# From one layer to the next: own rows by the matrix engine, and another order around the norm

**Profile.** How to read it: one execution, slowest core, us unless ns; L and a number is a source line. 1 busy time by engine, 2 the same in 40 slices (tenths; PEclk the granted TensorE clock), 3 DMA queues, 4 the chain that set the end, 5 groups by cost and what they waited for, 6 DMA issues and landing times. The chain is left out here.

```text
span 371.7 us, 7277 instructions; the slowest of 8 cores (366.5 to 371.7 us)
## 1 busy us (share of the span) xinstructions
PE 315.0 (85%) x2735; PEld 208.4 (56%) x2735; DVE 296.0 (80%) x642; ACT 212.0 (57%) x368; POOL 192.0 (52%) x116
## 2 busy tenths in 40 slices
PE   5835489898699888999887999698899969999994
PEld 1421125455245445556355788486687757777883
DVE  5497966999989956887869789999997963889854
ACT  4463384595547567654447768466688733554321
POOL 7336456487539547551517654346567850767000
PEclk9995558999689999999989999899999989999998
DMA  7666660000000302110131313112224322441000
GB/s 199 199 170 209 175 236 2 2 4 0 2 1 8 106 28 89 61 58 0 30 122 58 115 57 115 58 57 90 90 93 157 100 90 90 142 160 60 2 2 28
DMA packets 15919, 30.36 MB, mean 82 GB/s; under 512 B 2137, under 2 KB 11227, under 8 KB 15884
## 3 DMA queue, kind: packets, MB, share of 16 engines
q1 hardware_dynamic: 15884, 29.89, 25.9%
HBM read 28.02 MB, written 1.84 MB: 80 GB/s over the span
## 5 line engine op out<-in xcount | busy, mean ns | idle before, releaser
L86 PE MATMUL bank<-s_xT,b_wffn 128*128 128x512 f16 x192 | 51.5, 411 | 4.8 <-DVE b_g L990 4.8
L539 POOL TENSOR_TENSOR b_pT<-b_ex,b_pT 128x1280 f16<-128x1280 f32 x16 | 43.2, 2701 | 15.0 <-ACT b_pT L389 15.0
L1253 POOL TENSOR_TENSOR a_pn<-a_ex,a_pn 128x768 f16<-128x768 f32 x16 | 26.4, 1651 | 45.9 <-DVE a_pn L1536 45.9
L1135 POOL TENSOR_TENSOR s_w<-s_stage_pieces,s_w 128x1600 f16<-128x1600 f32 (+2 forms) x13 | 39.4, 3033 | 16.9 <-ACT s_w L1126 16.5
L802 ACT ACTIVATE b_ex<-bank 128x512 f32<-128x512 f32 (+1 forms) x48 | 21.8, 526 | 30.7 <-PE bank L599 28.5
L377 POOL TENSOR_TENSOR b_hT<-b_gp,b_hT 128x512 f16<-128x512 f32 x15 | 21.2, 1411 | 31.0 <-ACT b_hT L808 31.0
L86 PE MATMUL bank<-s_xo,s_w 128*128 128x256 f16 x300 | 35.2, 273 | 0.0
L86 PEld LDWEIGHTS bank<-s_xT,b_wffn 128*128 128x128 f16 x192 | 17.9, 103 | 25.9 <-DVE b_g L990 5.7
L86 PEld LDWEIGHTS bank<-s_xo,s_w 128*128 128x128 f16 x300 | 29.2, 98 | 3.8 <-issue 0.4
L891 DVE CUSTOM_DVE_ANT_0 b_masked<-bank,b_causal 128x512 bf16<-128x512 f32 (+1 forms) x64 | 27.2, 484 | 3.0 <-PE bank L569 3.0
L86 PE MATMUL bank<-b_wdown,b_hT 128*128 128x256 f16 x192 | 24.1, 276 | 3.8 <-POOL b_hT L377 3.5
(11 more groups left out here) (228 smaller groups left out, 763.8 us busy)
## 6 DMA issues: line engine op xcount, KB each, us to landing
s_stage_pieces<-in_w SPq DMA_DIRECT2D x8, 800.0 KB, 4.4
fp_codes<-in_codes SPq DMA_DIRECT2D x6, 512.0 KB, 8.2
fp_scales<-in_scales SPq DMA_DIRECT2D x6, 512.0 KB, 9.3
s_stage_pieces<-in_w SPq DMA_DIRECT2D x4, 768.0 KB, 4.8
b_stage<-in_wqk SPq DMA_DIRECT2D x4, 512.0 KB, 4.2
s_stage_pieces<-in_wo SPq DMA_DIRECT2D x4, 512.0 KB, 3.5
s_stage_pieces<-in_wqk SPq DMA_DIRECT2D x4, 512.0 KB, 3.3
qk_stacks<-b_raw SPq DMA_DIRECT2D x12, 128.0 KB
```

What stands on the lines that cost most here:

```text
L86: mm = pe.matmul(out, lhs[c][a], rhs[c][b], start=start and c == 0 and i == 0, stop=stop and c == n - 1 and i == 2, skip_group_check=True)
L539: pool.tensor_tensor(pT[:, h % 2, 1, :], ex[:, h % 2, :], pT[:, h % 2, 0, :], ALU.subtract).then_inc(p_lo, 1)
L1135: eng.tensor_tensor(lo, full, hi, ALU.subtract).then_inc(self.lo_done, 1)
L1253: pool.tensor_tensor(pn[:, n % 2, 1, :], ex[:, n % 2, :], pn[:, n % 2, 0, :], ALU.subtract).then_inc(pn_lo, 1)
```

**Starting point.**

| What | Value |
|---|---|
| Median of 3 runs | 375.62 us (374.11 to 375.9) |
| The profiled execution | 373.47 us, span 371.7 us |
| Spans of the eight cores | 366.5 to 371.7 us |
| PE / DVE / ACT / POOL busy | 85% / 80% / 57% / 52% |
| Mean granted TensorE clock, cores | 0.927 to 0.939 |
| End of layer one (last own instruction to the meeting) | about 181.7 us from the start |
| First exponential of layer two | 191.5 us from the start |

**Task.**

```python
x = L0_attn_x                                  # (4, 512, 256)
xn = _layernorm(x)
s = _L0_attn_ref(xn, ...)                      # 16 heads of 16, causal; out @ Wo.T + bo
g = _silu(_L0_ffn_ref(xn, ...))                # gelu(xn @ Wg.T) * (xn @ Wu.T) @ Wd.T, weights of 4 bits, 2048 hidden
x = x + s * g
xn = _layernorm(x)                             # the change acts from the end of g to here, and on
s = _L1_attn_ref(xn, ...)                      # 16 heads of 128, causal, with biases
g = _silu(_L1_ffn_ref(xn, ...))                # 16 experts of 176, best 4, and a shared one
return x + s * g
```

**Patch.**

- A tile `own` holds, for each of the two sharers, the identity times 1 or 0 (1 for this core). After the norm PE multiplies the rows' parts by it and adds both sharers in PSUM, so that this core's own columns stand in two banks; VectorE copies these banks to xo. Before, VectorE chose them from xT at the start of layer two.
- In the last step of layer one ScalarE rounds the last hidden chunk before it copies oT, VectorE makes its last piece of weights after the chunk's low part, and PE does the first half of the output product, then the down product, then the second half. The fills before and after are gone.
- The high parts of the norm's second half are made by ScalarE from x, not by VectorE from the normalised rows.
- In layer two GpSimd makes the visibility masks first and the ranking masks after; VectorE makes its mask after the first head's query; PE projects the first head's query before the second head's keys; both maxima and both exponentials of the first head come ahead of the next head's query.

```diff
-        TURN_FILL = 5
-        COPY_FILL = 5
+        own = sb("own", [P, SHARERS, P], F16)
...
                         output_turn(1, H0 // 2)
-                        fill(X[2], TURN_FILL)
+                        def output_product(cc, i):
+                            for t in (2 * i, 2 * i + 1):
+                                mm = split_product(pe, X[i][:, (t % 2) * D:(t % 2 + 1) * D],
+                                                   [[oT[:, cc, a, tile_cols(t)] for a in range(2)]],
+                                                   [[wo[:, a, cc, :] for a in range(2)]], False, cc == DC - 1)
+                            return mm
+                        for i in range(2):
+                            output_product(0, i)
+                        for j in range(2):
+                            down(f - 1, (2 * j, 2 * j + 1))
                         pe.wait_ge(ot_done, 2)
                         for i in range(2):
-                            for t in (2 * i, 2 * i + 1):
-                                mm = split_product(...both halves of oT and wo...)
-                            mm.then_inc(wo_mm, 1)
-                            if i == 0:
-                                for j in range(2):
-                                    down(f - 1, (2 * j, 2 * j + 1))
+                            output_product(1, i).then_inc(wo_mm, 1)
                         fill(X[2], NORM_FILL)
                         pe.wait_ge(gp_r, NCH0)
                         for j in range(2):
                             ln1.tensor(pe, j)
-                        fill(X[2], COPY_FILL)
+                        pe.wait_ge(qkvo_hi, 6)
+                        pe.wait_ge(e_q, 2)
+                        for a in range(2):
+                            for c2 in range(DC):
+                                for j in range(2):
+                                    for k in range(SHARERS):
+                                        pe.matmul(FB[a][:, c2 * OWN + j * P:c2 * OWN + (j + 1) * P], parts1[:, j, a, k, c2, :],
+                                                  own[:, k, :], start=k == 0, stop=k == SHARERS - 1, skip_group_check=True)
...  ScalarE, early in layer one
+                for k in range(SHARERS):
+                    act.activation(own[:, k, :], ident[:, :], ACT.Copy, scale=mine[:, k:k + 1]).then_inc(qkvo_hi, 1)
...  ScalarE, the copy of oT
-                    if s == H0 + 1:
+                    if s == STEPS - 1:
                         act.wait_ge(ot_mm, 2)
...  ScalarE, the norm
                 ln1.scalar_parts(act, 0)
+                ln1.scalar_parts(act, 1)
...  VectorE, the last step and the norm
                         hidden_lo(dve, f - 1)
+                        piece_lo(dve, len(pieces) - 1)
...
-                ln1.high(dve, 1)
                 ln1.low(dve, 1)
...  GpSimd, layer two: memset and affine_select of sees first, of lower_g and lower_e after
...  PE, layer two
                     if n == -3:
-                        pe.wait_ge(own_done, 1)
+                        pe.wait_ge(own_done, 2)
...                      project(0, 0), and then
+                    if n == -3:
+                        project(1, 1, KB(1))
...  ScalarE, layer two, ahead of high(n + 3, 0)
+                    if n == -2:
+                        for f in range(2):
+                            softmax_exp(0, f)
...  VectorE, layer two
-                def choose_own_xn():
-                    xT4, xo4 = xT.rearrange("p a c t -> p (a c) t"), xo.rearrange("p a c t -> p (a c) t")
-                    do(dve.tensor_scalar(xo4, xT4[:, :, 0:T:2], mine[:, 0:1], None, ALU.mult))
-                    dve.scalar_tensor_tensor(out=xo4, in0=xT4[:, :, 1:T:2], scalar=mine[:, 1:2], in1=xo4,
-                                             op0=ALU.mult, op1=ALU.add).then_inc(own_done, 1)
+                def copy_own_xn():
+                    for a in range(2):
+                        dve.tensor_copy(xo[:, a].rearrange("p c t -> p (c t)"), psum[6 + a][:, :]).then_inc(own_done, 1)
...
                     if n == -3:
+                        low(0, 0)
                         mask()
-                        low(0, 0)
...
                         maxima(n + 2, 0)
+                    if n == -2:
+                        maxima(0, 1)
```

More of the change, by code:

```diff
@@ L712, in _ @@
                         output_turn(1, H0 // 2)
-                        fill(X[2], TURN_FILL)
+                        def output_product(cc, i):
[8 more added lines that the diff above has]
+                            down(f - 1, (2 * j, 2 * j + 1))
                         pe.wait_ge(ot_done, 2)
                         for i in range(2):
-                            for t in (2 * i, 2 * i + 1):
-                                mm = split_product(pe, X[i][:, (t % 2) * D:(t % 2 + 1) * D],
-                                                   [[oT[:, cc, a, tile_cols(t)] for a in range(2)] for cc in range(DC)],
-                                                   [[wo[:, a, cc, :] for a in range(2)] for cc in range(DC)], False, True)
-                            mm.then_inc(wo_mm, 1)
-                            if i == 0:
-                                for j in range(2):
-                                    down(f - 1, (2 * j, 2 * j + 1))
+                            output_product(1, i).then_inc(wo_mm, 1)
                         fill(X[2], NORM_FILL)
@@ L1011, in _ @@
                     for i in piece_steps(s):
-                        piece_lo(dve, i)
+                        if i < len(pieces) - 1:
+                            piece_lo(dve, i)
                 def twice_silu(i):
@@ L1233, in _ @@
                     pool.memset(sees[r][:, :], 0.0).then_inc(made, 1)
-                for m in (lower_g, lower_e):
-                    pool.memset(m[:, :, :], 1.0).then_inc(made, 1)
-                pool.wait_ge(made, 4)
+                pool.wait_ge(made, 2)
                 for r in range(SHARERS):
@@ L1239, in _ @@
                                        pattern=[[-1, BLOCK]], channel_multiplier=SHARERS).then_inc(made, 1)
+                for m in (lower_g, lower_e):
+                    pool.memset(m[:, :, :], 1.0).then_inc(made, 1)
+                pool.wait_ge(made, 6)
                 for m, n in ((lower_g, G), (lower_e, E)):
@@ L1353, in _ @@
                         project(n + 3, 1, KB(n + 3))
-                    if n == -3:
-                        project(1, 1, KB(1))
                     if n == SHARE_STEP:
@@ L1456, in _ @@
                         act.activation(bo[:, 0, :], bost, ACT.Copy).then_inc(g_hi, 1)
-                    if 0 <= n + 2 < NI:
+                    if 0 < n + 2 < NI:
                         softmax_exp(n + 2, 0)
@@ L1493, in mask @@
                 def mask():
-                    dve.wait_ge(made, 8)
+                    dve.wait_ge(made, 4)
                     do(dve.tensor_scalar(unseen[:, 0], sees[0][:, :], 0.0, None, ALU.mult))
@@ L1606, in route @@
                                           ALU.subtract).then_inc(s_parts, 1)
-                choose_own_xn()
+                copy_own_xn()
                 for n in range(-3, NI):
```

**Outcome.** Faster: a run takes 1.2% less time than it did.

The changed kernel took 370.75 us (median of 4 runs) against 374.87 us for the kernel before (median of 4 runs); the ratio is 0.9884 with a 95% interval of 0.9842 to 0.9926. The profiled execution took 369.6 us; its slowest core, core 6, had a span of 367.9 us.

What follows compares the result with a forecast made beforehand. No engine is full; a chain of waits from layer one's last chunk to layer two's first softmax sets the time. 1.2 + 0.5 + 2.2 = 3.9 us, nearly all kept, gives 371.8 us, range 369.9 to 374.2.

Steps and rivals of the forecast that it cites:

- The end of layer one: Last chunk of layer one: hidden chunk rounded first, half the output product replacing idle matmuls, down product starts earlier; 1.2 us gained.
- The norm: Norm after layer one: VectorE's 1.26 us rounding of the second half goes to free ScalarE, starting earlier; about 0.5 us.
- The start of layer two: First projections to first softmax: bank copies replace the choice, masks made first, scores wait less; 2.2 us, some clock included.
- the early first exponential: Start of layer two: second part's maximum no longer waits for the next head's query; inside the 2.2 us, unsized alone.
- The other side: Second layer's start: low clock on a longer, busier stretch eats more than gained, to 377.6 us; slower by over 0.5%: 0.03.
- Nearly all kept: Heads after the first softmax of layer two: they follow in a fixed rhythm, so nearly all of 3.9 us stays.

**Why the prediction was right, and which step in it failed.**

The main cause: the chain of waits from the last chunk of layer one to the first head of layer two became 3.73 us shorter on the mean of the cores (36.98 to 33.25 us, from the last turn of outputs to the first head's output), and behind it only 0.25 us was given back (165.43 and 165.68 us from there to VectorE's last instruction). The forecast was 371.8 us, 3.8 us less than the 375.62 us known then (its terms add up to 3.9); measured were 370.75 us against 374.87 us, 4.1 us less, and a ratio of 0.9884 (0.9842 to 0.9926).

- **The end of layer one, forecast 1.2 us: right, measured 1.03.** Rounding the last hidden chunk ahead of the copy of the output tile, and doing half of the output product in the wait, brought the norm's first statistics from 8.06 to 7.03 us after the last turn, on every core. With this part and the norm's put back alone, the stretch took 8.06 us again.
- **The norm, forecast 0.5 us: right, measured 0.53.** VectorE's cast of 1.26 us went to ScalarE, whose four passes took 2.06 us in place of 1.08 for two, but began before VectorE could have. Before, the cast had started at 177.59 beside a GpSimd subtraction that ran from 177.41 to 178.57, and ended 0.28 us behind it; a cast of the same shape without such company took 0.43 us (lines of the kernel before, core 2, below the list). The Trainium skill says of this, in "SBUF — State Buffer", section "Who interferes with whom", that VectorE in its two-port modes and GpSimd exclude one another for a whole instruction; the trace agrees with 1.26 us beside 0.43.
- **The start of layer two, forecast 2.2 us with the clock: the sum was right, its inside was not.** At full clock the stretch from the first product to the first output went from 19.84 to 18.61 us, 1.23 gained; on the five of eight cores that had run the first scores at the low clock it gained 1.48 more, 0.93 on the mean of eight. 1.23 + 0.93 = 2.16 us. The forecast had not said how much of its 2.2 us was clock, and it did not see the loss told next, so that the two numbers meet is in part luck.
- **The step that failed: taking the early first exponential as gain.** The prediction counted as gained that the first head's second maximum no longer waits for the next head's query. The first exponential did come 2.35 us earlier even against the cores at full clock, but from there to the first subtraction it took 4.26 us in place of 3.14. With both exponentials ahead, ScalarE makes the next query's high part late, and VectorE, in whose order the low part of that query stands ahead of the first head's normalising, waits 1.39 us for it. A cast behind it then runs into a subtraction of GpSimd and takes 0.78 us in place of 0.43. With the exponentials alone put back behind the query, the first output came 0.70 us earlier than in the changed kernel, on all eight cores of its one profile: that piece of the change is a loss.
- **What carried the start: the own columns by PE.** With the choice put back on VectorE the first output came 1.10 us later; with the old order of layer two's start put back and the own columns left with PE, 0.38 us later. With both as before it is 1.23 us at full clock, so the order alone is worth 0.15 and the own columns alone 0.86. Either alone was also enough that no core had the low clock at the first scores, so the 0.93 us of the clock belong to neither alone. Without its early exponentials the new order would be worth 1.08 us (0.38 and the 0.70 above). The two bank copies took 1.29 us where the choice had ended 2.70 us after the start of layer two. The choice had also held up GpSimd, for whose masks VectorE waited 0.29 us in the kernel before: the two selects took 1.98 us beside the choice, in the kernel before and again with the choice put back, and 0.75 us without it.
- **The other side, forecast as the low clock on a busier stretch: it did not come at the start.** There all cores ran at full clock. With matmuls on zeros put into PE's idle stretch in the kernel before, the low clock was gone there on all eight cores of one profile, and the change shortens the same stretch: the scores' weights waited 2.05 us before and wait 0.44 us after, the matmuls 1.77 us and not at all. But at the fifth of the fifteen steps from head to head, where VectorE ranks the groups and PE waits 3.28 us, all eight cores of the changed kernel showed the low clock and only three had before; this step and the next took 18.90 us on the mean in place of 18.59, a loss of 0.3 us that the other steps made good. The kernel before with idle matmuls, without the low clock at the start, was not seen to be faster either (373.79 and 374.82 us, beside 372.69 to 376.35).
- **"Nearly all kept": right on the mean.** From the first to the last head's output the cores took 107.34 us before and 107.30 after on the mean, but single cores from 105.8 to 108.5 and from 106.0 to 108.6. So a core's own total says little about a change of 1 us.

Not settled: the kernel with the end of layer one put back lost 3.1 us by the ratios where its stretches lost 1.56. The intervals allow both.

The lines of the kernel before for the norm, core 2: a cast without company, then the GpSimd subtraction beside which the norm's cast ran.

```profile
163.77 0.43 DVE L931 CAST b_oparts<-b_o 128x512 f16<-128x512 f32 x1
...
177.41 1.16 POOL L173 TENSOR_TENSOR b_pT<-b_pT 128x512 f16<-128x512 f32 x1 [4.22 <-ACT b_pT L183]
```

**What to carry to other kernels.**

Follow a chain to the instruction that feeds the next stage, not to the first sign of it: with the exponentials starting 2.35 us earlier the first output came 1.23 us earlier, in the main because they pushed back a small rounding that stands ahead of the next engine's work. Put an engine's instructions in the order in which the next engine will ask for them. And read a change of some microseconds as differences between marks on every core: the stretches repeat to 0.04 us, while whole times scatter by several.

**What the runs showed of the hardware.**

Behind the same idle stretch one core showed the low clock and another did not. In the kernel before PE waited 1.77 us ahead of the first scores on all eight cores, and five of them showed it, as the first of the two cores below. These are lines of PE's timeline, first core 2, then core 1; six matmuls take 2.01 us there and 1.15 here, and the granted clock is 0.53 from 187.40 to 189.20 us on core 2 and 1.00 from 186.80 to 188.60 on core 1, by the windows, of which the third fence gives core 1's.

```profile
187.38 2.01 PE L86 MATMUL bank<-a_kk,a_qq 128*128 128x512 f16 x6 [1.77 <-DVE a_qq L1505]
```

```profile
186.91 1.15 PE L86 MATMUL bank<-a_kk,a_qq 128*128 128x512 f16 x6 [1.77 <-DVE a_qq L1505]
```

```profile
186.80:188.60 1.80, 1.69 (x13) 1.23 (x14) 1.42 (x4) 0.00 (x0) 0.00 (x0) 1.00 0.29 107
```

The low clock came again at the step in which VectorE ranks the groups and PE waits 3.28 us. The first fence is core 6 of the kernel after, the second core 0 of the kernel that differs from it only in the old order at the start of layer two: the same six matmuls behind nearly the same wait, at 1.2 GHz (granted clock 0.50 from 231.90 to 233.50 us) and at 2.4 GHz (1.00 from 233.85 to 234.75 us).

```profile
232.03 1.46 PE L86 MATMUL bank<-s_xo,s_wqk 128*128 128x256 f16 x6 [3.28 <-DVE a_vv L1523]
```

```profile
233.89 0.83 PE L86 MATMUL bank<-s_xo,s_wqk 128*128 128x256 f16 x6 [3.29 <-DVE a_vv L1519]
```

In that one profile of the kernel with the old order, all eight cores took 10.03 to 10.05 us for this head's step and 105.4 us for the fifteen, against 10.66 to 11.52 and up to 108.6 in the kernel after. Its measured ratio, 0.9890, shows no such lead, so this is not shown to be a merit of that order.

Over all cores the two places read so. In the kernel before the five cores that had the low clock at the first scores ran the ranking step's six matmuls in 0.83 us, and the three others in 1.46. In the kernel after, with the idle matmuls, and with the exponentials put back, no core had it at the first scores and all eight took 1.46 us at the ranking step. But with the choice back on VectorE, and with the old order back, no core had it at either place, and with the end of layer one back the eight took 0.83 to 1.04 us. These are one profile of each kernel; what decides it is open. The Trainium skill, in "TensorE: Matmul & The Clock Gate", section "What's actually happening", says that the number of slow matmuls at a start differs from run to run with the phase of the monitor that watches the engine; that cores of one execution differ behind equal waits, 2.01 us beside 1.15, is the same kind of scatter and agrees with it.

Two small rankings of 32 elements a row on VectorE, which stand in VectorE's order ahead of what PE waits for there, took 1.19 and 2.04 us while GpSimd subtracted; the tensor operations just before them, on rows of the same length with one operand in PSUM, took 0.19 beside the same subtraction. Each of the slow two ended 0.02 us behind the GpSimd instruction beside it. These lines are from the timeline of core 6 of the kernel after.

```profile
226.68 1.65 POOL L1266 TENSOR_TENSOR a_pn<-a_ex,a_pn 128x768 f16<-128x768 f32 x1 [2.84 <-DVE a_pn L1550]
...
226.94 0.19 DVE L1575 TENSOR_TENSOR a_geq<-bank,a_gmax_copy 128x32 f16<-128x32 f32 x1
227.16 1.19 DVE L1579 TENSOR_TENSOR a_geq<-a_geq,a_lower_g 128x32 f16<-128x32 f16 x1
...
228.28 2.13 POOL L1147 TENSOR_TENSOR s_wv<-s_stage_pieces,s_wv 128x1024 f16<-128x1024 f32 x1
228.39 2.04 DVE L1580 TENSOR_TENSOR a_gcmp<-a_gcmp,a_geq 128x32 f16<-128x32 f16 x1
```

GpSimd can be the one that is held. Its two selects for the visibility masks took 1.98 us while VectorE chose the own columns from xT (first line, core 2 of the kernel before; VectorE's choice ran from 182.02 to 184.72) and 0.75 us while VectorE copied the banks (second line, core 6 of the kernel after).

```profile
183.00 1.98 POOL L1238 TENSOR_SCALAR_AFFINE_SELECT a_sees<-a_sees 128x256 bf16<-128x256 bf16 x2
```

```profile
179.99 0.75 POOL L1248 TENSOR_SCALAR_AFFINE_SELECT a_sees<-a_sees 128x256 bf16<-128x256 bf16 x2
```
